# Slot attention: keys read in a second layout and scaled by GpSimd, a reordered unit, set-up ahead of the norm

### What does this kernel compute?

```python
Pn = rmsnorm(P, input_norm_w)            # P = ctx_1024, 128 x 257 x 128
k_proj = Pn @ Wk.T
v_proj = Pn @ Wv.T
for _ in range(3):
    sn = rmsnorm(slots, slot_norm_w)
    q_proj = sn @ Wq.T
    scores = einsum('bkd,bmd->bkm', q_proj, k_proj) * SCALE
    attn = softmax(scores, axis=-2)      # over the 32 slots
    attn = attn / (sum(attn, axis=-1, keepdims=True) + EPS)
    updates = einsum('bkm,bmd->bkd', attn, v_proj)
    slots = gru_cell(updates, slots, gru_wih, gru_whh, gru_bih, gru_bhh)
```

### Which lines change?

The cross attention runs its key set-up one batch further ahead on VectorE, GpSimd and ScalarE, and keeps each key's mean and variance, which it stores to memory at its end. Slot attention no longer squares its keys: it reads those moments, works out the factors of all 128 sequences at once (a logarithm and an exponential on ScalarE, a few transposes) in a block that now stands ahead of the layer norm with the weights, and stores them as long rows (258 per sequence). The media come in twice, as rows and already transposed (a second input, `ctxT`), four sequences to a load, and the rows of factors are read back spread to all 128 partitions. GpSimd scales both forms, so VectorE's scaling, TensorE's turns and ScalarE's copies of the keys are gone. The key order is now row 3p+t in tile t. Half of the first group's keys are scaled beside the layer norm, the rest within unit 0. In a unit, the squares of the slots move from VectorE to ScalarE, the GRU's VectorE work goes ahead of the softmax sums, the next unit's query and mean square go ahead of the mixes, and the next unit's first scores go between the two mixes.

```diff
+                pool.tensor_copy(moments[:, bass.ds(n, 1), :, :].rearrange("p b t m -> p (b t) m"),
+                                 meanvar[k % 2][:, :, :]).then_inc(moments_kept, 1)
...
-                    variance(n + 3, (k + 3) % U)
-                if inside(n + 2, B):
-                    scale(n + 2, (k + 2) % U)
+                    scale(n + 3, (k + 3) % U)
+                if inside(n + 4, B):
+                    variance(n + 4, (k + 4) % U)
...
-                if inside(n + 2, B):
-                    normalise(n + 2, (k + 2) % U)
+                if inside(n + 3, B):
+                    normalise(n + 3, (k + 3) % U)
...
+        def load_media(sp, n, p, k, signal):
+
+            at = slice(4 * k, 4 * k + 4)
+            media = d["ctx"][bass.ds(n, 4), :, :]
+            sp.dma_start(keysT[p][:, at, :], d["ctxT"][:, bass.ds(n, 4), :]).then_inc(signal, 16)
+            sp.dma_start(raw[k % 2][0:ST - 1, :, :, :],
+                         media[:, 0:M - 2, :].rearrange("b (p t) d -> p b t d", t=3)).then_inc(signal, 16)
+            sp.dma_start(raw[k % 2][ST - 1:ST, :, 0:2, :], media[:, M - 2:M, :].unsqueeze(0)).then_inc(signal, 16)
+
+        def load_rows(sp, n, k):
+
+            rows = d["s_key_rows"][bass.ds(n, 4), :]
+            sp.dma_start(row_rstd[k % 2][:, :, :], rows.unsqueeze(0).to_broadcast([P, 4, 3 * ST])).then_inc(row_loaded[k % 2], 16)
+
+        def scale_keys(pool, n, p, b):
+
+            pool.tensor_tensor(keysT[p][:, b, :], keysT[p][:, b, :], row_rstd[b // 4 % 2][:, b % 4, :],
+                               ALU.mult).then_inc(keysT_ready, 1)
+
+        def scale_rows(pool, n, p, b):
+
+            r = key_rstd[:, bass.ds(n, 1), :].rearrange("p b t -> p (b t)").unsqueeze(2).to_broadcast([ST, 3, D])
+            pool.tensor_tensor(keys[p][:, b, :, 0:D], raw[b // 4 % 2][:, b % 4, :, :], r, ALU.mult)
+
...
-            layer_norm(core, "s_ln", xT, slots, 1e-5, beside=load_weights)
...
+        def first_rows(sp):
+            sp.dma_start(d["s_key_rows"], split_rows[:, :, :].rearrange("b t p -> b (t p)")).then_inc(rows_stored, 16)
+            sp.wait_ge(rows_stored, 16)
+            for k in range(4):
+                if k >= 2:
+                    sp.wait_ge(keysT_ready, 4 * k - 4)
+                if k >= 2:
+                    load_media(sp, 4 * k, 0, k, first_loaded[k])
+                load_rows(sp, 4 * k, k)
+
+        def first_keys(pool, first, last):
+            for b in range(first, last):
+                if b % 4 == 0:
+                    pool.wait_ge(first_loaded[b // 4], 48)
+                    pool.wait_ge(row_loaded[b // 4 % 2], 16 * (b // 8) + 16)
+                scale_rows(pool, b, 0, b)
+                scale_keys(pool, b, 0, b)
+
+        def half_first(pool):
+            pool.wait_ge(cols_kept, 1)
+            first_keys(pool, 0, GB // 2)
+
+        layer_norm(core, "s_ln", xT, slots, 1e-5, beside=first_rows, beside_pool=half_first)
         with ExitStack() as rctx:
...
+        def step(g, p):
+            if not inside(g, NCH) or isinstance(g, int) and g == 0:
+                return
+            for k in range(4):
+                sp.wait_ge(keysT_ready, g * GB + 4 * k - 4)
+                if k == 0 and inside(g - 2, NCH):
+                    sp.wait_ge(mix_ready, 2 * UG * g - 2 * UG)
+                    sp.wait_ge(score_ready, 2 * UG * g - 2 * UG)
+                load_media(sp, g * GB + 4 * k, p, k, quad_loaded[k % 2])
+                load_rows(sp, g * GB + 4 * k, k)
+
...
+        def prepare(g, p, b):
+            if b % 4 == 0:
+                pool.wait_ge(quad_loaded[b // 4 % 2], 96 * g - 48 + 48 * (b // 8))
+                pool.wait_ge(row_loaded[b // 4 % 2], 32 * g + 16 + 16 * (b // 8))
+            scale_rows(pool, g * GB + b, p, b)
+            scale_keys(pool, g * GB + b, p, b)
+        def invert_norm(u):
+            pool.wait_ge(mean_kept, u + 1)
+            if inside(u - 1, UN):
+                pool.wait_ge(score_kept, 2 * u)
+            pool.tensor_tensor(srstd[:, :], mean_sq[:, :], minus_half[:, 0:2], ALU.pow).then_inc(srstd_ready, 1)
         def unit(u, g, i, p):
             if inside(u, UN):
+                invert_norm(u)
+                if isinstance(u, int) and u == 0:
+                    first_keys(pool, GB // 2, GB)
+                for n, b in coming(g, i):
+                    prepare(g + 1, 1 - p, b)
...
+        def first_scores(u, g, i, p):
+            if i == UG:
+                g, i, p = g + 1, 0, 1 - p
+            if i == 0:
+                pe.wait_ge(keysT_ready, g * GB + GB // 2)
+            if i == 1:
+                pe.wait_ge(keysT_ready, g * GB + GB)
+            pe.wait_ge(query_kept, u + 1)
+            scores(u, i, p, 0)
         def unit(u, g, i, p):
-            news = coming(g, i) if inside(u, UN) else []
             if inside(u, UN):
-                if i == 0:
-                    pe.wait_ge(keysT_ready, g * GB + GB)
-                pe.wait_ge(query_kept, u + 1)
-                scores(u, i, p, 0)
+                scores(u, i, p, 1)
+                turn_scores(u, 0)
             if inside(u - 1, UN):
                 if inside(u - 2, UN):
                     pe.wait_ge(cand_in_ready, u - 1)
                 turn_update(u - 1)
             if inside(u, UN):
-                turn_scores(u, 0)
-                scores(u, i, p, 1)
+                turn_scores(u, 1)
             if inside(u - 1, UN):
+                pe.matmul(z_bank, hh_w[:, 1, :], slots[:, bass.ds(at(g, i - 1), HS)], start=True, stop=False)
                 pe.wait_ge(updT_ready, u)
                 pe.matmul(r_bank, in_w[:, 0, :], updT[:, :], start=False, stop=True).then_inc(r_ready, 1)
-            if inside(u, UN):
-                turn_scores(u, 1)
-                pe.wait_ge(mean_kept, u + 1)
-                for n, b in news[:1]:
-                    turn_keys(n, 1 - p, b)
-            if inside(u - 1, UN):
-                pe.matmul(z_bank, hh_w[:, 1, :], slots[:, bass.ds(at(g, i - 1), HS)], start=True, stop=False)
                 pe.matmul(z_bank, in_w[:, 1, :], updT[:, :], start=False, stop=True).then_inc(z_ready, 1)
                 pe.matmul(xn_bank, in_w[:, 2, :], updT[:, :], start=True, stop=True).then_inc(xn_ready, 1)
             if inside(u, UN):
-                for n, b in news[1:2]:
-                    turn_keys(n, 1 - p, b)
-                mix(u, i, p, 0)
                 sl = slots[:, bass.ds(at(g, i), HS)]
                 if inside(u - 1, UN):
                     pe.wait_ge(tanh_r_ready, u)
                 pe.matmul(hn_bank, hh_w[:, 2, :], sl, start=True, stop=True).then_inc(hn_ready, 1)
-                for n, b in news[2:]:
-                    turn_keys(n, 1 - p, b)
                 pe.wait_ge(hn_kept, u + 1)
                 pe.matmul(r_bank, hh_w[:, 0, :], sl, start=True, stop=False)
+                if inside(u + 1, UN):
+                    transform_slots(u + 1, g, i + 1)
+                mix(u, i, p, 0)
+                if inside(u + 1, UN):
+                    first_scores(u + 1, g, i + 1, p)
                 mix(u, i, p, 1)
-                if inside(u + 1, UN):
-                    transform_slots(u + 1, g, i + 1, news[-1][0] + 1 if news else B)
-        for b in range(GB):
-            turn_keys(b, 0, b)
-        transform_slots(0, 0, 0, GB)
...
-            news = coming(g, i) if inside(u, UN) else []
             if inside(u, UN):
                 act.wait_ge(srstd_ready, u + 1)
                 keep_scores(u, 0)
+                keep_scores(u, 1)
             if inside(u - 1, UN):
                 act.wait_ge(update_turned, u)
                 act.copy(updT[:, :], update_bank).then_inc(updT_ready, 1)
-            if inside(u, UN):
-                keep_scores(u, 1)
-                exponentials(u, 0)
-            for n, b in news[:1]:
-                keep_keysT(n, 1 - p, b)
-            if inside(u - 1, UN):
                 act.wait_ge(r_ready, u)
                 act.activation(tanh_r[:, :], r_bank, ACT.Tanh, scale=0.5, bias=half_b[:, 0:1]).then_inc(tanh_r_ready, 1)
             if inside(u, UN):
-                exponentials(u, 1)
+                exponentials(u, 0)
             if inside(u - 1, UN):
                 act.wait_ge(z_ready, u)
                 act.activation(tanh_z[:, :], z_bank, ACT.Tanh, scale=0.5, bias=half_b[:, 1:2]).then_inc(tanh_z_ready, 1)
-            for n, b in news[1:2]:
-                keep_keysT(n, 1 - p, b)
+            if inside(u, UN):
+                exponentials(u, 1)
             if inside(u - 1, UN):
                 act.wait_ge(cand_in_ready, u)
                 act.activation(cand[:, :], cand_in[:, :], ACT.Tanh, bias=core.vec("bih_n")).then_inc(cand_ready, 1)
...
-            for n, b in news[2:]:
-                keep_keysT(n, 1 - p, b)
-            if inside(u, UN):
-                for n, b in coming(g, i + 1)[:-1]:
-                    squares(n, b)
             if inside(u + 1, UN):
+                square_slots(u + 1, g, i + 1)
```

(180 more changed lines are left out.)

82 lines of the change are left out of this document (40 added, 42 removed).

### What did one profiled run look like?

One profiled execution on the slowest core, in us unless ns is written; L12 is line 12 of the kernel. 1 busy time (PEld: TensorE's weight loads), 2 busy tenths in 40 slices (PEclk: granted clock), 3 DMA queues, 4 the chain that ended last, 5 costly groups with the idle time before them and its releaser, 6 DMA issues. The chain is left out here.

```text
span 2817.7 us, 83388 instructions
## 1 busy us (share of the span) xinstructions
PE 2529.1 (90%) x32775; PEld 1908.3 (68%) x32775; DVE 1669.3 (59%) x4440; ACT 1262.2 (45%) x3736; POOL 635.6 (23%) x1439
## 2 busy tenths in 40 slices
PE   6999999989998999999999998883888888877988
PEld 4888888863446999999999996332555555543654
DVE  2677777747885444444444442563777777764954
ACT  2777777760002222222222233124666566633656
POOL 1666666630000000000000000003232222202630
PEclk7999999999999999999999999795999899997999
DMA  2111111125000000000000001001111111000000
GB/s 76 33 30 32 30 32 31 30 69 152 1 1 12 9 8 9 14 9 9 14 9 9 15 7 41 0 9 42 32 31 32 30 30 32 24 1 8 3 9 30
DMA packets 86900, 69.80 MB, mean 25 GB/s; under 512 B 4921, under 2 KB 84289, under 8 KB 85569
## 3 DMA queue, kind: packets, MB, share of 16 engines
q1 hardware_dynamic: 86592, 65.33, 7.6%
HBM read 56.92 MB, written 8.26 MB: 23 GB/s over the span
## 5 line engine op out<-in xcount | busy, mean ns | idle before, releaser
L965 ACT COPY a_v_sb<-banks 128x512 f32<-128x512 f32 x256 | 169.1, 661 | 546.5 <-PE banks L892 546.5
L981 DVE SCALAR_TENSOR_TENSOR a_q_sb<-banks,a_ks_sb 128x512 f32<-128x512 f32 x256 | 177.1, 692 | 267.0 <-PE banks L892 267.0
L892 PE MATMUL banks<-a_xnc_sb,xT_sb 128*64 128x128 f32 x4096 | 269.8, 274 | 7.3 <-DMA a_xnc_sb<-a_xn 6.8
L892 PE MATMUL banks<-a_xnc_sb,a_wv_sb 128*64 128x128 f32 x4096 | 268.7, 273 | 0.0
L935 PE MATMUL banks<-a_out_sb,a_wo_sb 64*128 64x128 f32 x4096 | 261.2, 278 | 0.9 <-DVE a_xc_sb L1002 0.9
L935 PEld LDWEIGHTS banks<-a_out_sb,a_wo_sb 64*128 64x128 f32 x4096 | 238.1, 188 | 9.2 <-DVE a_out_sb L991 1.0
L892 PEld LDWEIGHTS banks<-a_xnc_sb,xT_sb 128*64 128x64 f32 x4096 | 233.4, 137 | 9.9 <-issue 8.2
L892 PEld LDWEIGHTS banks<-a_xnc_sb,a_wv_sb 128*64 128x64 f32 x4096 | 233.9, 137 | 0.0
L1071 POOL COPY e_share_sb<-e_weight_sb 128x32 f32<-128x32 f32 (+1 forms) x8 | 1.6, 211 | 989.1 <-SPq L1026 921.9
L769 PE MATMUL banks<-a_xn_sb,a_wk_sb 128*64 128x512 f32 x1024 | 221.7, 596 | 2.4 <-PEq L96 2.4
L970 ACT ACTIVATE a_norm_sb<-banks,eps 128x8 f32<-128x8 f32 x256 | 68.5, 268 | 293.4 <-PE banks L926 293.4
(11 more groups left out here) (281 smaller groups left out, 5261.4 us busy)
## 6 DMA issues: line engine op xcount, KB each, us to landing
x_raw_sb<-ctx SPq DMA_DIRECT2D x128, 128.0 KB, 2.0
s_raw_sb<-ctx SPq DMA_DIRECT2D x128, 86.0 KB
s_raw_sb<-ctx SPq DMA_DIRECT2D x128, 42.5 KB
a_wo_sb<-a_wo SPq DMA_DIRECT2D x2, 2048.0 KB, 32.1
xT_sb<-xT SPq DMA_DIRECT2D x1, 2048.0 KB, 8.0
a_wk_sb<-a_wk SPq DMA_DIRECT2D x1, 2048.0 KB, 10.2
a_x<-xT_sb SPq DMA_DIRECT2D x1, 2048.0 KB, 14.7
a_xn<-a_xn_sb SPq DMA_DIRECT2D x1, 2048.0 KB, 8.1
```

Of the source, the lines that this page charges most:

```text
L892: last = pe.matmul(bank[r * LD:(r + 1) * LD, i * LN:(i + 1) * LN], w[:, h * LD:(h + 1) * LD], xnc[k][:, r, :], start=True, stop=True)
L965: act.copy(v[:, :, g * HB:(g + 1) * HB], v_bank[g % 2][:, :].rearrange("p (h n) -> p n h", n=LN)).then_inc(v_kept, 1)
L981: dve.scalar_tensor_tensor(q[:, :, g * HB:(g + 1) * HB], q_bank[g % 2][:, :].rearrange("p (h n) -> p n h", n=LN), 0.0, sums, ALU.max, ALU. ...
```

### How long did it take before?

| what | value |
|---|---|
| time, median of 3 (lowest to highest) | 2822.82 us (2821.09 to 2825.41) |
| the profiled execution's own time / its span | 2819.5 us / 2817.7 us |
| TensorE busy | 2529.1 us, 90% |
| VectorE busy | 1669.3 us, 59% |
| ScalarE busy | 1262.2 us, 45% |
| GpSimd busy | 635.6 us, 23% |
| mean granted TensorE clock | 0.945 |

### What did the forecast say?

The prediction took slot attention's 48 units, round trips through engines none of which is full, to decide the time. It summed 55 - 25 + 5 = 35 us off, about 2785 us, but said 2780 us, range 2735 to 2818.

### Did it help?

Faster: a run takes 2.7% less time than it did.

The kernel after the change takes 2748.65 us (median of 4 runs, 2742.69 to 2751.21); the kernel before, run beside it, 2824.11 us (2821.09 to 2830.16). The ratio is 0.9725, 95% interval 0.9702 to 0.9747: 2.75% faster, 75 us. The profiled executions have spans of 2817.7 and 2745.4 us, 72.3 us apart.

The account below looks back on a forecast made before the run.

Parts of the forecast that it names:

- The cross attention changes next to nothing, since TensorE is busy 368.75 of 370 us: Cross attention: earlier key set-up and one small copy per batch on GpSimd change next to nothing, TensorE being busy 368.75 of 370 us.
- A unit gets 1.15 us shorter, mostly because the key work leaves VectorE, ScalarE and TensorE; the order adds a little: Slot attention's 48 units: 12.05 us each falls to 10.9 with key work gone from three engines, 55 us off.
- the forecast allowed 1.2: Slot attention: late units preparing no keys still take 10.86 us, so lifting key work alone gives at most 1.2 us a unit.
- GpSimd needs 2.8 us a key: Slot attention's key scaling on GpSimd: 384 + 258 columns take about 2.8 us a key, 45 us a group, fitting six units.
- Set-up gives 5 us: Slot attention before its units: first 16 keys took 39 us; now eight run beside the norm; about 5 us off.
- hold unit 0 up for 22 us: Slot attention's set-up: eight of the first 16 keys (8 x 2.8 = 22 us) run beside the norm, eight hold up unit 0.
- A group's first load waits for the last mix two groups back and holds the next factor up, 25 us in all: Slot attention's group starts: an 8 us load, then two keys ahead of the next factor; about 4 us a group, 25 lost.
- GpSimd's scaling runs half slower beside VectorE, and the kernel ends slower: Slot attention, strongest opposite case: 4.2 us a key, a group 79 us instead of 72, ending near 2870 us; slower 0.10.

### Why the prediction's time was near and its sum was not

The forecast was 2780 us; 2748.65 us were measured, inside its range (2735 to 2818), with a gain of 75 us where about 43 were forecast. The forecast's own sum gave 35 us, which is 2788 us; the other 8 had no source.

The main cause of the gain is the new order of a unit in slot attention, whose work is 48 units, six for each group of 16 sequences. With all key preparation of the later groups left out of both kernels, the 48 units take 506.4 us in the new order and 571.9 in the old, 65.5 us less. The new way of preparing keys took half of that back: it costs 46.4 us of the units in the new kernel (552.8 with it), where the old way costs 13.3 in the old kernel (585.2 with it), so the units gained 32.4 us in all. Nearly all of the 46.4 us lies in the first units of the groups (106.3 us against 70.0 without key work in groups 1 to 6, 22.4 against 13.5 in group 0), which so became longer than in the kernel before (27 us in groups 1 to 6, 6 us in group 0). Beside the units stand the set-up ahead of the first one (28.7 us less by the two timelines) and the cross attention's order (17.5 us less when that part alone was put into the kernel before); the code behind slot attention, which the change doesn't touch, took 4.8 us more.

- **The cross attention changes next to nothing, since TensorE is busy 368.75 of 370 us: wrong, this step failed.** The part alone gave 17.5 us. A matmul row that is full doesn't prove that nothing waits: the profile models the ends of matmuls, so short waits can vanish in them. The weight loads told it: before, they waited 12.0 us in 200 us for GpSimd's scaled keys, after, none of that is left. The number of matmuls in the same 370 us (2272, then 2334) shows the gain that the busy share hides. The Trainium skill has a rule that bears on this in "Perfetto Trace Analysis", section "Identifying the Most-Contended Engine": the busy share of matmuls is no good measure of how near TensorE is to its limit; the share of its peak arithmetic that a kernel reaches and the busy share of LDWEIGHTS, the weight loads, are. This trace agrees: the weight loads' share stood at 315.68 of 370 us before and rose to 329.32.
- **A unit gets 1.15 us shorter, mostly because the key work leaves VectorE, ScalarE and TensorE; the order adds a little: the term (55 us) came out near by luck, its split was the wrong way round.** All units but the first ones of groups 0 to 6 are together 66.1 us shorter, about 1.6 us each. But with the key work left out of the old order all units together were only 13.3 us shorter, 0.3 us a unit where the forecast allowed 1.2: its 12.05 us a unit were an average over units of which 9 in 24 had a mean granted clock of 0.75 to 0.89, and the late unit without key work that it was set against (10.86 us) had one of 1.00. VectorE's waits show why so little came of it: before it could take the maximum of a unit's scores, it waited 1.6 us a unit for TensorE to turn them in the kernel before, and 3.0 without its key work. A unit of 10.86 us with the engines at rest much of the time is a chain of waits, and an order that breaks the chain can go below it. It went to 9.32 us: without key work, that wait fell from 3.0 us a unit to 0.3, and the new order gave 1.1 of it back as a wait for the mix, the product of the softmax with the keys.
- **GpSimd needs 2.8 us a key: mis-sized by a factor of 1.9.** A key takes 1.48 us where nothing stands against it. The row that the forecast came from, 1119 ns for 256 columns, was a mean over instructions that were mostly lengthened: in the kernel before the same line has a minimum of 724 ns and a median of 1204, and one that began 0.01 us behind a VectorE multiply of two on-chip operands took 1.31 us.
- **Set-up gives 5 us: the term was mis-sized.** From the start of slot attention to the first factor (the norm's factor, with which a unit starts) it gave 28.7 us, and 6.4 went back in unit 0, net 22. Before, the sixteen first keys came one every 2.4 us, after the norm and with ScalarE waiting for the loads; after, half are ready when the norm ends. The other half was to hold unit 0 up for 22 us. It took 12.4 us of GpSimd there, and with no later keys to prepare unit 0 took 13.5 us, less than the 16.0 of before. In the changed kernel GpSimd then waited 6.3 us more for the next group's first rows of factors and scaled two of its keys ahead of the next unit's factor, so what unit 0 takes beyond 13.5 us (22.4 in all) is the next group's doing and not the first keys'.
- **A group's first load waits for the last mix two groups back and holds the next factor up, 25 us in all: the mechanism was right.** Against the same units of before the loss is 27.4 us. It is made of other sizes than forecast: the load of about 1.5 MB takes 11.7 to 13.3 us from its first issue to the first scaling instead of 8, the two keys 3 us instead of 5.6, so that a first unit takes 17.7 us in the mean where the others take about 10. With the loads let go after the last scores instead of the last mix the kernel took 2718.39 us, 30 us less, all of it in those first units.
- **GpSimd's scaling runs half slower beside VectorE, and the kernel ends slower: the first came true of single instructions (1.18 us instead of 0.82), the second didn't happen.** In the mean a key took 1.64 us, not 4.2, and GpSimd has room: 16 keys of 1.64 us and six factors of 0.69 us are about 30 us of a group's 68.

What is left open: the new order was measured alone only without key work, not with the old key preparation in place; and how much of its 65.5 us belongs to the scores made ahead, to the GRU's place on VectorE and to the squares on ScalarE each was not tried.

### What carries over to other kernels?

A row of the same kernel with the suspected work absent is the best estimate of what lifting that work can give; here it said at most 1.2 us a unit (0.3 were measured), and any more had to come from the order. Set it against units at the same granted clock. When TensorE's matmul row is full, look at the waits of its weight loads and count the matmuls per microsecond before writing a stretch off. When a load into a double buffer waits for the last reader of all that it feeds, split the wait: let the load go when its own buffer's last reader is done, and put the other wait on the engine that writes the other buffer.

### What did the runs show of the hardware?

In this trace GpSimd and VectorE block each other when both run a multiplication with two operands from the on-chip memory, and the one that starts second waits. The timeline of the changed kernel, GpSimd first by 0.02 us, and 127 us later VectorE first by 0.06:

```profile
1953.72 0.82 POOL L1351 TENSOR_TENSOR s_keys_sb<-s_raw_sb,s_key_rstd_sb 86x384 f32<-86x384 f32 x1
1953.74 1.22 DVE L1798 TENSOR_TENSOR s_attn_sb<-s_less_sb,s_rtotal_sb 86x384 f32<-86x384 f32 x1
...
2080.26 0.56 DVE L1798 TENSOR_TENSOR s_attn_sb<-s_less_sb,s_rtotal_sb 86x384 f32<-86x384 f32 x1
2080.32 1.18 POOL L1351 TENSOR_TENSOR s_keys_sb<-s_raw_sb,s_key_rstd_sb 86x384 f32<-86x384 f32 x1
```

Whoever comes second takes 1.2 us instead of 0.55 (VectorE) or 0.82 (GpSimd). VectorE is on the path here and GpSimd isn't, so this near tie decides how long a unit takes: units of the first kind take 9.98 us with VectorE busy 8.32 us of them, units of the second kind 9.32 with about 7.7, as long as a unit with no key work at all. The 0.66 us between them is what VectorE's instruction takes longer. The Trainium skill has the rule in "SBUF — State Buffer", section "Who interferes with whom": a VectorE instruction with two inputs from SBUF, the on-chip memory, contends with a GpSimd instruction that reads it, and the order of issue decides who blocks. Both cases of it stand in these four lines.

The clock was the other surprise. In the changed kernel with no key work, two units of 9.32 us at a granted clock of 1.00, in which TensorE was busy 7.69 us each, are followed by one of 12.06 us at 0.72 with the same instructions: part of it ran at 1.2 instead of 2.4 GHz, and it cost 2.7 us, more than the order gives a unit (65.5 us in 48 units, 1.4 us).
